# Gathered key blocks inside a dense key-value stage: products, sums and recurrent steps placed differently

### What does this kernel compute?

```python
sim = jnp.einsum('pbnhd,hkpd->pbnhk', q, keys)
s, i = jax.lax.top_k(sim, k)                      # 8 of 64, two halves, 8 heads
all_scores = (sx[..., :, None] + sy[..., None, :]).reshape(b, n, h, k * k)
all_idx = (ix[..., :, None] * nk + iy[..., None, :]).reshape(b, n, h, k * k)
scores, pk = jax.lax.top_k(all_scores, k)         # 8 of 64 per head
idx = jnp.take_along_axis(all_idx, pk, axis=-1)   # 64 of 4096 rows per token
o = jnp.einsum('bnd,bnhkd->bnhk', inputs, key_in[idx])
o = jax.nn.gelu(o, approximate=False) * jax.nn.softmax(scores, axis=-1)
out = jnp.einsum('bnhk,bnhkd->bnd', o, key_out[idx])
# recurrence over 256 steps (16 sequences, 256 units):
a = xw_t + prev_h @ Wh
next_c = sigmoid(f) * prev_c + sigmoid(i) * tanh(g)
next_h = sigmoid(o) * tanh(next_c)
```

### What was edited?

- Gathered blocks are taken at other iterations (7, 12, 17, 22 in place of 6, 12, 18, 24), and their selection begins 16 slots earlier: the offsets of similarity, selection, index and weights move by -16 or -4 slots.
- The 64 output products go into every one of 30 slots, not only into slots with a step; waits tie them to the gate reading or the seed of a neighbouring step, and the seeds to them.
- Dots of odd rows stay on VectorE; for even rows GpSimd multiplies and ScalarE sums. They cover 39 slots instead of 28.
- Steps stand in half slots, 1.6 slots apart.
- Indices are formed by three additions of halves in place of one reduction, in dense and gathered blocks.

```diff
-        SPARSE_AT = (6, 12, 18, 24)
+        SPARSE_AT = (7, 12, 17, 22)
...
-            e.tensor_reduce(ixy, eq.rearrange("p (q a) r -> p q r a", q=2), AX.X, ALU.add).then_inc(tk, 1)
+            e.tensor_tensor(eqh[:, :, 0:4], eqh[:, :, 0:4], eqh[:, :, 4:8], ALU.add).then_inc(tk, 1)
             e.wait_ge(tk, k + 13)
+            e.tensor_tensor(eqh[:, :, 0:2], eqh[:, :, 0:2], eqh[:, :, 2:4], ALU.add).then_inc(tk, 1)
+            e.wait_ge(tk, k + 14)
+            e.tensor_tensor(ixy, eqh[:, :, 0], eqh[:, :, 1], ALU.add).then_inc(tk, 1)
...
-        GAP10 = 15
-        END = 16 * ND
+        GAP10, END = 32, 32 * ND
 
         def ready(b):
-            return 16 * SPARSE_AT[SB.index(b)] + 17 if b in SB else 16 * DB.index(b) + 26
+            return 32 * SPARSE_AT[SB.index(b)] + 34 if b in SB else 32 * DB.index(b) + 52
 
         def input_product(b):
-            return 16 * SPARSE_AT[SB.index(b)] + 12 if b in SB else 16 * DB.index(b) + 20
+            return 32 * SPARSE_AT[SB.index(b)] + 24 if b in SB else 32 * DB.index(b) + 40
 
         step_pos, turn10 = [], 0
         for t in range(8 * NBLK):
             turn10 = max(turn10 + GAP10, 10 * ready(t // 8))
             if t % 8 == 7 and t // 8 + 1 < NBLK:
-                turn10 = max(turn10, 10 * input_product(t // 8 + 1) + 10)
+                turn10 = max(turn10, 10 * input_product(t // 8 + 1) + 20)
             step_pos.append(-(-turn10 // 10))
         IN = len([p for p in step_pos if p < END])
         TAIL = 8 * NBLK - IN
-        step_pos = step_pos[:IN] + [END + 2 * k for k in range(TAIL)]
-        seed_pos = [step_pos[0] - 2] + [max(step_pos[t - 1], step_pos[t] - 2) for t in range(1, 8 * NBLK)]
-        steps_at = {g: [t for t in range(8 * NBLK) if step_pos[t] == g] for g in range(-32, END + 2 * TAIL)}
-        seeds_at = {g: [t for t in range(8 * NBLK) if seed_pos[t] == g] for g in range(-32, END + 2 * TAIL)}
+        seed_pos = [step_pos[0] // 2 - 2] + [max(step_pos[t - 1] // 2, step_pos[t] // 2 - 2) for t in range(1, IN + 1)]
+
+        def steps_at(g, half=None):
+            return [t for t in range(IN) if step_pos[t] // 2 == g and half in (None, step_pos[t] % 2)]
+
+        def seeds_at(g):
+            return [t for t in range(IN + 1) if seed_pos[t] == g or (seed_pos[t] >= END // 2 and g == END // 2 - 1)]
...
-                if r < 64:
-                    e.wait_ge(s["s_dot"], 64 * k + r + 1)
+                if r < 64 and r % 2:
+                    e.wait_ge(s["s_dot"], 32 * k + r // 2 + 1)
+                elif r < 64:
+                    e.wait_ge(s["c_tr"], CTR + 32 * k + r // 2 + 1)
                 else:
                     e.wait_ge(s["s_out"], 64 * k + r - 63)
...
         def s_dot_vector(e, k, r):
+            j, landed, n = s_slot(128 * k + r)
+            if r == 1:
+                e.wait_ge(s["s_u7"], 3 * k + 1)
+            e.wait_ge(landed, n)
+            e.tensor_tensor_reduce(ring[j], ring[j], x_s.rearrange("p c d -> p (c d)"), 1.0, 0.0, ALU.mult, ALU.add,
+                                   o_s[:, r:r + 1]).then_inc(s["s_dot"], 1)
+
+        def s_product_gpsimd(e, k, r):
             j, landed, n = s_slot(128 * k + r)
             if r == 0:
                 e.wait_ge(s["s_u7"], 3 * k + 1)
             e.wait_ge(landed, n)
-            e.tensor_tensor_reduce(ring[j], ring[j], x_s.rearrange("p c d -> p (c d)"), 1.0, 0.0, ALU.mult, ALU.add,
-                                   o_s[:, r:r + 1]).then_inc(s["s_dot"], 1)
+            e.tensor_tensor(ring[j], ring[j], x_s.rearrange("p c d -> p (c d)"), ALU.mult).then_inc(s["we"], 1)
+
+        def s_dot_scalar(e, k, r):
+            e.wait_ge(s["we"], WE + 32 * k + r // 2 + 1)
+            x = ring[s_slot(128 * k + r)[0]]
+            e.activation(x, x, ACT.Copy, accum_out=o_s[:, r:r + 1]).then_inc(s["c_tr"], 1)
 
         def s_gelu_scalar(e, k):
-            e.wait_ge(s["s_dot"], 64 * k + 64)
+            e.wait_ge(s["s_dot"], 32 * k + 32)
+            e.wait_ge(s["c_tr"], CTR + 32 * k + 32)
             e.activation(o_s, o_s, ACT.Gelu).then_inc(s["s_act"], 1)
...
-        IN_AT, IN_N, OUT_AT, OUT_N = -64, 28, -30, 29
-
-        out_of, zero_of, sum_of = {}, {}, {}
-        for k in range(NSP):
-            C, n = 16 * SPARSE_AT[k], 0
-            zero_of[[g for g in range(C + OUT_AT - 5, C) if steps_at[g]][0]] = k
-            turns = [g for g in range(C + OUT_AT, C + OUT_AT + OUT_N) if steps_at[g]]
-            for g in turns:
-                due = 64 if g == turns[-1] else 64 * (g - C - OUT_AT + 1) // OUT_N
-                out_of[g], n = (k, n, due), due
-            sum_of[turns[-1]] = k
+        IN_AT, IN_N, OUT_AT, OUT_N = -79, 39, -34, 30
+        zero_at = {[g for g in range(16 * c - 45, 16 * c) if steps_at(g)][0]: k for k, c in enumerate(SPARSE_AT)}
+        sum_at = {[g for g in range(16 * c - 4, 16 * c + 16) if steps_at(g)][0]: k for k, c in enumerate(SPARSE_AT)}
 
         def outs(g):
-            if g in out_of:
-                k, a, b = out_of[g]
-                return [(k, n) for n in range(a, b)]
+            for k in range(NSP):
+                j = g - 16 * SPARSE_AT[k] - OUT_AT
+                if 0 <= j < OUT_N:
+                    return [(k, n) for n in range(64 * j // OUT_N, 64 * (j + 1) // OUT_N)]
             return []
+
+        def next_step(g, half):
+            return min([t for t in range(IN) if step_pos[t] >= 2 * g + half] + [IN])
+
+        def outs_before_seed(t):
+            out = [k * 64 + n + 1 for g in range(step_pos[t - 1] // 2, seed_pos[t]) for k, n in outs(g)] if t else []
+            return out[-1] if out else 0
+
+        def outs_tensor(e, g):
+            if outs(g):
+                t = next_step(g, 0)
+                if seed_pos[t] <= g:
+                    e.wait_ge(s["seed"], t + 1)
+                else:
+                    e.wait_ge(s["gt"], t)
+            for k, n in outs(g):
+                s_out_tensor(e, k, n)
...
-                    for t in steps_at[g]:
-                        for k, n in outs(g):
-                            e.wait_ge(s["seed"], t + 1)
-                            s_out_tensor(e, k, n)
+                    if steps_at(g):
+                        outs_tensor(e, g)
+                    for t in steps_at(g, 0):
                         step_tensor(e, t)
                     if i >= 0:
                         outmm_tensor(e, i, jp)
+                    for t in steps_at(g, 1):
+                        step_tensor(e, t)
+                    if not steps_at(g):
+                        outs_tensor(e, g)
...
+                    for t in seeds_at(g):
+                        if outs_before_seed(t):
+                            e.wait_ge(s["s_out"], outs_before_seed(t))
...
+                    for k, r in share(g, IN_AT, IN_N):
+                        if r % 2 == 0:
+                            s_dot_scalar(e, k, r)
...
+        def dots_vector(e, g):
+            for k, r in share(g, IN_AT, IN_N):
+                if r % 2:
+                    s_dot_vector(e, k, r)
...
-                    for k, r in dots[0:1]:
-                        s_dot_vector(e, k, r)
-                    for t in steps_at[g]:
+                    if not steps_at(g, 1):
+                        dots_vector(e, g)
+                    for t in steps_at(g, 0):
                         hidden_vector(e, t)
...
+                    for t in steps_at(g, 1):
+                        cell_vector(e, t)
+                        dots_vector(e, g)
+                        hidden_vector(e, t)
...
+                for r in range(66):
+                    if r < 64:
+                        s_in_gpsimd(e, k, r)
+                    if r >= 2 and r % 2 == 0:
+                        s_product_gpsimd(e, k, r - 2)
+                for n in range(64):
                     s_rows_gpsimd(e, k, n)
```

More of the change, by code:

```diff
@@ L1190, in window_end_tensor @@
             for q in range(4):
-                for k in sparse_at(g, -91 + 4 * q):
-                    e.wait_ge(s["s_tk"], 24 * k + 2 * q + 2)
-            for k in sparse_at(g, -75):
+                for k in sparse_at(g, -107 + 4 * q):
+                    e.wait_ge(s["s_tk"], 26 * k + 2 * q + 2)
+            for k in sparse_at(g, -91):
                 e.wait_ge(s["s_u7"], 3 * k + 1)
-            for k in sparse_at(g, -63):
+            for k in sparse_at(g, -79):
                 e.wait_ge(s["s_u7"], 3 * k + 2)
-            for k in sparse_at(g, -31):
+            for k in sparse_at(g, -35):
                 e.wait_ge(s["s_u7"], 3 * k + 3)
@@ L1208, in s_norm_scalar @@
             if k:
-                e.wait_ge(s["s_dot"], 64 * k)
+                e.wait_ge(s["s_dot"], 32 * k)
+                e.wait_ge(s["we"], WE + 32 * k)
             for c in range(2):
@@ L1247, in s_place2_vector @@
             tk = s["s_tk"]
-            e.wait_ge(tk, 24 * k + 11)
+            e.wait_ge(tk, 26 * k + 11)
             for h in range(8):
@@ L1278, in s_rows_vector @@
             tk = s["s_tk"]
```

(92 more changed lines are left out.)

79 lines of the change are left out of this document (40 added, 39 removed).

### What does the profiler show before the change?

One profiled execution on the slowest core, in us unless ns is written; L12 is line 12 of the kernel. 1 busy time (PEld: TensorE's weight loads), 2 busy tenths in 40 slices (PEclk: granted clock), 3 DMA queues, 4 the chain that ended last, 5 costly groups with the idle time before them and its releaser, 6 DMA issues.

```text
span 3269.0 us, 71387 instructions
## 1 busy us (share of the span) xinstructions
PE 2928.0 (90%) x27310; PEld 2183.4 (67%) x27310; DVE 1965.2 (60%) x7009; ACT 1222.1 (37%) x2833; POOL 995.9 (30%) x1128
## 2 busy tenths in 40 slices
PE   8999798888988889888898888996899977999999
PEld 4884575655765567656676555654566656999998
DVE  4554677754777547774577655655567755444444
ACT  2332322232332333323333233333455543555554
POOL 0546203533034330343303433001243421333333
PEclk9999999889999999989999899998999997999999
DMA  3542202322122221222212222101122123222222
GB/s 138 176 136 84 102 13 66 85 63 70 44 69 80 68 65 43 69 80 69 64 43 71 79 71 62 47 32 35 37 65 91 44 66 98 37 37 39 37 37 33
DMA packets 118897, 215.97 MB, mean 66 GB/s; under 512 B 28240, under 2 KB 84432, under 8 KB 115472
## 3 DMA queue, kind: packets, MB, share of 16 engines
q0 software_dynamic: 44688, 103.54, 12.7%
q1 hardware_dynamic: 73728, 107.83, 10.3%
q10 hardware_dynamic: 144, 0.03, 0.0%
HBM read 163.04 MB, written 48.27 MB: 65 GB/s over the span
## 4 chain that ended last, share of the span: by engine, by line
PE 71%; DVE 14%; issue 5%; ACT 4%; another core or an unknown queue 4%; DMA 2%; SPq 1%; POOL 1%; POOLq 0%; DVEq 0%; ACTq 0%
PE ps L1025 10%; PE ps L844 8%; PE ps L2479 8%; PE ps L2494 7%; PE ps L1102 6%; PE ps L1006 3%; PE ps L1068 3%; PE ps L420 2%; PE ps L431 2%; PE ps L266 2%; PE ps L1964 2%; PE ps L267 2%; PE ps L278 2%; PE ps L1392 1%
## 5 line engine op out<-in xcount | busy, mean ns | idle before, releaser
L1025 PE MATMUL ps<-arena 128*128 128x256 f32 x1792 | 515.3, 412 | 4.0 <-issue 1.5
L844 PEld LDWEIGHTS ps<-arena 128*128 128x128 f32 x3584 | 486.9, 199 | 30.4 <-issue 4.7
L844 PE MATMUL ps<-arena 128*128 128x128 f32 x3584 | 487.9, 282 | 2.6 <-issue 1.5
L206 POOL DMA_INDIRECT arena<-in_kinr,arena x256 | 253.8, 992 | 760.3 <-DVE arena L1290 514.4
L1025 PEld LDWEIGHTS ps<-arena 128*128 128x128 f32 x1792 | 324.9, 199 | 173.8 <-issue 142.1
L1102 PE MATMUL ps<-arena 128*16 128x256 f32 x4096 | 310.5, 403 | 76.2 <-DVE arena L1132 57.8
L206 POOL DMA_INDIRECT arena<-in_kout,arena x256 | 253.0, 988 | 388.8 <-PE ps L1392 304.5
L852 ACT ACTIVATE arena<-ps 128x256 f32<-128x256 f32 x448 | 168.6, 380 | 471.4 <-PE ps L844 422.3
L1123 DVE SCALAR_TENSOR_TENSOR arena<-arena 128x128 f32<-128x128 f32 x256 | 74.4, 291 | 435.1 <-ACT arena L1114 379.2
L1114 ACT ACTIVATE arena<-ps 128x256 f32<-128x256 f32 x256 | 98.0, 383 | 571.3 <-PE ps L1102 340.3
L2479 PE MATMUL ps<-arena 128*128 128x128 f32 x2272 | 265.4, 275 | 0.3 <-ACT arena L2515 0.3
(11 more groups left out here) (346 smaller groups left out, 5120.4 us busy)
## 6 DMA issues: line engine op xcount, KB each, us to landing
xw_scratch<-arena SPq DMA_DIRECT2D x32, 512.0 KB
arena<-xw_scratch SPq DMA_DIRECT2D x256, 64.0 KB
arena<-in_W SPq DMA_DIRECT2D x16, 1024.0 KB, 5.2
ys_scratch<-arena SPq DMA_DIRECT2D x71, 128.0 KB
xn_scratch<-arena SPq DMA_DIRECT2D x32, 129.0 KB, 3.1
arena<-in_xT SPq DMA_DIRECT2D x8, 512.0 KB, 8.0
arena<-in_kinT SPq DMA_DIRECT2D x8, 512.0 KB
arena<-in_xtb SPq DMA_DIRECT2D x32, 128.0 KB
```

The costliest lines, as they stand in the source:

```text
L206: e.indirect_dma_start(dst_, None, src, bass.IndirectOffsetOnAxis(ap=idx, axis=0)).then_inc(sem, 16)
L844: m = e.matmul(bank(b)[:, 128 * i:128 * i + 128], kin[:, k, 2 * jp + i, :], xcT[:, k, 128 * DB[blk]:128 * DB[blk] + 128], start=(k == 0), ...
L1025: m = e.matmul(bank(7)[:, 0:256], G[blk % 2][:, j, :], kout[:, j, :], start=(j == 0), stop=(j == 31))
```

### What were the times without the change?

| | us |
|---|---|
| median of 3 runs | 3277.68 |
| lowest, highest | 3268.14, 3282.65 |
| profiled execution: time, span | 3270.92, 3269.0 |
| busy: TensorE, VectorE, ScalarE, GpSimd | 2928.0, 1965.2, 1222.1, 995.9 |

### What happened to the run time?

Run time went down by 5.6%.

The changed kernel takes 3091.2 us (median of 8 runs, 3088.5 to 3096.7) against 3277.6 us on the same chip: a ratio of 0.9436, 95% interval 0.9424 to 0.9449, 186 us less. The range of the prediction ended at 3140 us.

The account below looks back on a forecast made before the run. The prediction took TensorE to bound the gathered-block stage wherever no gathered block is in hand; of 72 + 34 = 106 us at most it expected about 75 back: 3277.7 - 75 = 3203 us, range 3140 to 3262.

Parts of the forecast that it names:

- the ceiling of 106 us: Stage of the gathered blocks: at most 72 + 34 = 106 us to win over four blocks, about 75 us expected back.
- the 34 us for the iterations with dots: Slots with dots in the gathered-block stage: 28 x 0.30 = 8 us a block, 34 us over four blocks.
- 72 us for the sums: Slots where output rows are summed: 18 us a block of idleness and slower clock, 72 us over four blocks.
- Half slots: Steps every 1.6 slots should shorten the 57.8 us wait for the previous step's transpose, mostly in the same windows.
- The rival: Sums and seeds wait on each other; 140.5 us idle grows by half, only dots' 34 us return: 3314 us; slower 0.06.

### Why was the prediction too small?

**The direction and the place were right.** The prediction said that TensorE bounds the stage of the gathered blocks, that the time to win is its idle time and lost clock around them, and that the tail and the amount of TensorE work stay as they are. Of the 181 us between the two profiled executions 174 lie in that stage (1826 us before, 1652 after), with the same 17,380 TensorE instructions: 109 us of idle time, and 65 us of busy time that went as the granted clock rose from 0.94 to 0.99.

**The main cause** is lighter and more evenly spread work around TensorE's products. With all dots back on VectorE, steps back in whole slots and the index reduction back in place of the additions, all at once, the kernel took 3193.4 us against 3089.5 us: 104 us. Packing the dots into 28 slots as well, as before, took it to 3248.4 us. Together that is 159 us of the 182 us by which the kernel before, at 3271.8 us, is slower on that chip. None of the three parts carries it alone: undone singly the split of the dots cost 38 to 45 us, half slots 28 to 38 and the additions 31 to 40. The 39 slots were not undone by themselves.

**The step that failed is the ceiling of 106 us, and in it the 34 us for the iterations with dots.** (An iteration is 16 slots, one dense block.) The prediction read 4.00 us a slot in a window of 100 us with dots and 3.70 us in a quiet one, and took 0.30 us x 28 slots = 8 us a block, 34 us in all. Cut by iterations, the kernel before takes 135.7 us for the two that hold one block's dots, 4.24 us a slot. The one iteration with all of a dense block's work and with neither dots, sums nor selection takes 55.4 us there (3.46 us a slot), and such an iteration 52.8 us in the changed kernel (3.30 us a slot). So the iterations with dots lay 25 to 30 us a block above the quiet pace, 100 to 120 us in all, about three times as much as the prediction had. Two misreadings made the difference:

- The window for the dots, 900 to 1000 us, began 29 us before the iterations with dots did (928.9 us); those 29 us belong to an iteration of 59.1 us without dots.
- The window taken as undisturbed, 800 to 900 us, held gathered work too. TensorE's lines in it (busy us, mean ns, idle before) show a gathered block's input product (L1429), its last sums (L1392) and the next one's selection (L1219, L1220):

```profile
L1429 PE MATMUL ps<-arena 128*128 128x512 f32 x8 | 3.8, 592 | 0.0
...
L1392 PE MATMUL ps<-arena 128*32 128x256 f32 x10 | 2.4, 382 | 1.3 <-DMA arena<-in_kout,arena 1.2 <-issue 0.2
L1219 PE MATMUL ps<-arena 128*128 128x256 f32 x8 | 2.4, 380 | 0.0
L1220 PE MATMUL ps<-arena 128*128 128x256 f32 x8 | 2.4, 379 | 0.0
```

These four take 11.0 of the 100 us. The "106 us at most" was therefore no bound: with the prediction's 72 us for the sums these rows leave room for some 172 to 192 us, and 186 us came.

**Not all of that is the price of the dots themselves.** In the changed kernel a block's dots lie in three iterations, which take 170.0 us; the same three took 194.8 us before. Iterations 8 and 9 alone, the second block's pair, shrank by 23.2 us; undone one at a time in the changed kernel, the split of the dots costs these two 13.8 us, half slots 7.3 us and the additions 2.0 us. Over the whole kernel the split of the dots was worth 38 to 45 us by itself, not far from the 34 us; what the prediction missed in these iterations is what else ran slowly there.

**The sums were half right.** The prediction gave 72 us to idle time and clock in the iterations with sums and put the cause in bursts of sums ahead of a step. Those iterations gained 45 us (607 to 562). The sums' own products, which the prediction set aside as fixed at 108.3 us, took 84.0 us in the changed kernel. But the bursts are not the cause by themselves: putting the sums back into slots with a step, all else as changed, left the kernel at 3089.9 us. The same edit on a kernel with dots, half slots, additions and the 39 slots already undone cost 66 us. Bursts of sums cost much there and nothing in the changed kernel; they are no fixed price.

**Half slots were counted inside other windows, and the additions not at all.** Steps back in whole slots, 1.5 slots apart, brought the wait for the previous step's transpose back from 28.4 to 52.4 us and cost 28 to 38 us. The reduction of 1919 ns against three additions of 445 + 292 + 292 = 1029 ns is 0.9 us in each of 28 dense blocks, 25 us of VectorE time. Put back alone it cost 31 to 40 us, and TensorE's transposes waited 50.6 us for the end of that chain, against 22.2 us with the additions. In the kernel before, with the same reduction, they waited only 10.3 us, and 8.2 us in the run with the reduction, all dots on VectorE in 28 slots and whole-slot steps. So this wait is not one that the kernel before had: it comes up once the rest is faster, and how much of the 104 us is the additions' no run parts.

**The rival did not come.** Waits that tie sums to gates and seeds were to let the idle time ahead of steps and sums grow from 140.5 us by half. It fell to 31.3 + 17.6 = 48.9 us.

What stays open: with all these parts undone, sums in bursts and the gathered blocks at their old iterations, the kernel is 29 us slower than the one before. The earlier start of selection and the order of dots within a slot are left in it, and were not tried apart. Nor is it settled what holds TensorE ahead of the weight-layout products, where the profile names no releaser ("issue": 60.4 us before, 30.8 after, 108.2 with dots, half slots, additions and the 39 slots undone).

### What carries over to other kernels?

In a software pipeline, cut the trace at an instruction that comes once per iteration and compare iterations that hold the same work; round windows mix phases, and the quiet one may not be quiet. Where TensorE bounds at about 90% busy, look at the granted clock together with the idle time: here 109 us less of it came with 65 us less busy time for the same products. A part that costs nothing when undone alone may cost much when others are undone too (sums in bursts: 0 to 7 us against 66 us): undo parts together as well as alone.

### What did the runs show of the hardware?

Products on GpSimd slow VectorE. The step's first instruction on VectorE, which reads two tensors from SBUF, takes 290 ns on average in the run with the dots back on VectorE, where GpSimd only gathers, and 340 ns in the changed kernel; a dot takes 418 ns there and 510 ns here:

```profile
L1351 DVE CUSTOM_DVE_ANT_0 arena<-arena 128x256 f32<-128x256 f32 x256 | 99.4, 418 | 0.2
...
L1128 DVE SCALAR_TENSOR_TENSOR arena<-arena 128x128 f32<-128x128 f32 x256 | 74.2, 290 | 377.3 <-ACT arena L1119 358.8 <-issue 17.8
```

```profile
L1128 DVE SCALAR_TENSOR_TENSOR arena<-arena 128x128 f32<-128x128 f32 x256 | 87.1, 340 | 338.3 <-ACT arena L1119 332.9 <-issue 4.7
...
L1354 DVE CUSTOM_DVE_ANT_0 arena<-arena 128x256 f32<-128x256 f32 x128 | 65.3, 510 | 0.2
```

Taken one by one in the trace of the changed kernel, it is a matter of meeting a product: the 222 step instructions during which GpSimd ran no product took 289 ns on average, the 34 that met one 674 ns. Of the dots, 91 met none and took 416 ns, and 36 met one in part and took 750 ns. Gathers made no such difference (290 ns beside one, 289 without).

So taking dots from VectorE freed less of it than they had cost: in iterations 8 and 9 it computes 21 dots in place of 64, but its busy time fell only from 100.4 to 91.3 us. The Trainium skill, "GPSIMD Engine Reference", section "1. Specifications", says that GpSimd's SBUF interfaces are shared with VectorE and that instructions with two SBUF inputs contend; the trace agrees, by the 674 for 289 ns.

The reduction over 1024 fp16 elements takes 1919 ns, and the addition that takes in the same 1024 elements as two inputs of 512 takes 445 ns, 1919/445 = 4.3 times less. Over as many elements as the reduction, a `tensor_tensor` on fp16 takes 683 ns in the changed kernel, 2.8 times less:

```profile
L928 DVE TENSOR_TENSOR arena<-arena 128x1024 f16<-128x1024 f16 x28 | 19.1, 683 | 0.0
```

The Trainium skill, "VectorE: DVE Perf Modes", section "The perf-mode tier table (the rule you actually need)", gives `tensor_reduce` only the slowest of the modes and `tensor_tensor` on bf16 in SBUF a doubled one. The trace, on fp16, agrees with the order; the 2.8 times is more than a doubling, and what makes up the rest no run here shows.
